# Gram matrices of a channel-attention kernel: high and low halves in one tile, diagonal cross products beside the diagonal, channel sums by running additions on GpSimd

### What does this kernel compute?

```python
x_ = x.reshape(B, C, Hd, DOWN, Wd, DOWN).mean(axis=(3, 5))
qk = conv1x1(x_, qk_w, qk_b).reshape(B, 2, nh, hd, Hd * Wd)
q, k = (qk[:, 0], qk[:, 1])
q = q / jnp.maximum(jnp.linalg.norm(q, axis=-1, keepdims=True), EPS)
k = k / jnp.maximum(jnp.linalg.norm(k, axis=-1, keepdims=True), EPS)
attn = jax.nn.softmax(jnp.einsum('bhdn,bhen->bhde', q, k) * temperature[None], axis=-1)
out = jnp.einsum('bhde,bhen->bhdn', attn, v).reshape(B, C, H, W)
return conv1x1(out, proj_w, proj_b)
# and around it:
x = x + _L0_conv_ref(_gn(x), ...)
```

### What does the change do?

`xT_hi` and `xT_lo` become halves of one tile `xT`, without columns of ones and zeros. One 512-column matmul makes hi\*hi of the first block row (columns 0 to 383) and, in the next 128 columns, hi\*lo of the first diagonal block; hi\*lo and lo\*hi of its remaining 256 columns follow. The third diagonal block takes hi\*hi and hi\*lo in one product of 2x128 columns. For these two diagonal blocks lo\*hi, the transpose of hi\*lo, is not computed: DVE adds half of hi\*hi to hi\*lo into a tile `diag`, which `gram_parts` reads. A Gram update has 7 matmuls in place of 9. The channel sums come from GpSimd, which adds each centred chunk into `pooled_sum`; DVE's pooling of chunk j waits for the addition of chunk j-2, and `partition_stats` reduces the sum. The small tiles `ones_col` and `own_head` change shape.

```diff
-        g_hi = sb("g_hi", [P, NT, CG], F32R)
-        g_lo = sb("g_lo", [P, NT, CG], F32R)
-        xT_hi = sb("xT_hi", [P, 2, CG], F32R)
-        xT_lo = sb("xT_lo", [P, 2, CG], F32R)
+        g_hi = sb("g_hi", [P, NT, C], F32R)
+        g_lo = sb("g_lo", [P, NT, C], F32R)
+        xT = sb("xT", [P, 2, 2 * C], F32R)
+        diag = sb("diag", [P, 2, P])
+        pooled_sum = sb("pooled_sum", [P, NT * PCH])
...
         def gram_parts(g):
-            gram_c = gram_b[:, CG - P:2 * CG - 3 * P]
-            return ((g[:, 0, 0:P], gram_a[:, 0:P], half_rstd), (g[:, 0, P:CG], gram_a[:, P:CG], rstd),
-                    (g[:, 1, P:2 * P], gram_b[:, 0:P], half_rstd), (g[:, 1, 2 * P:CG], gram_b[:, P:CG - P], rstd),
-                    (g[:, 2, 2 * P:C], gram_c[:, 0:P], half_rstd), (g[:, 2, C:CG], gram_c[:, P:CG - 2 * P], rstd))
+            return ((g[:, 0, 0:P], diag[:, 0, :], rstd), (g[:, 0, P:C], gram_a[:, P:C], rstd),
+                    (g[:, 1, P:2 * P], gram_b[:, 0:P], half_rstd), (g[:, 1, 2 * P:C], gram_b[:, P:2 * P], rstd),
+                    (g[:, 2, 2 * P:C], diag[:, 1, :], rstd))
...
+            def channel_sums_of(s):
+                for j in range(NCH):
+                    pool.wait_ge(centred, NCH * s.b + j + 1)
+                    if j == 0:
+                        wait_count(pool, channel_summed, s.b)
+                        nc.gpsimd.tensor_copy(pooled_sum[:, :], pooled[:, j % 2, :]).then_inc(chunk_summed, 1)
+                    else:
+                        pool.wait_ge(chunk_summed, NCH * s.b + j)
+                        nc.gpsimd.tensor_tensor(pooled_sum[:, :], pooled_sum[:, :], pooled[:, j % 2, :], ALU.add)\
+                            .then_inc(chunk_summed, 1)
+
+            for b in range(B):
+                channel_sums_of(fixed(b))
...
             def gram(s, c):
-                h, l = xT_hi[:, c % 2, :], xT_lo[:, c % 2, :]
+                h, l = xT[:, c % 2, 0:C], xT[:, c % 2, C:2 * C]
+                both = xT[:, c % 2, :].rearrange("p (v t n) -> p v t n", v=2, t=NT)
                 first, final = c == 0, c == NCH - 1
-                three_passes(gram_a[:, 0:CG], (h[:, 0:P], l[:, 0:P]), (h[:, 0:CG], l[:, 0:CG]), first, final)
-
-                three_passes(gram_b[:, 0:CG - P], (h[:, P:2 * P], l[:, P:2 * P]),
-                             (h[:, P:CG], l[:, P:CG]), first, final, skip=True)
-                three_passes(gram_b[:, CG - P:2 * CG - 3 * P], (h[:, 2 * P:3 * P], l[:, 2 * P:3 * P]),
-                             (h[:, 2 * P:CG], l[:, 2 * P:CG]), False, final, skip=True)\
-                    .then_inc(gram_done, 1)
+
+                nc.tensor.matmul(gram_a[:, :], h[:, 0:P], xT[:, c % 2, 0:4 * P], start=first, stop=False,
+                                 skip_group_check=True)
+                nc.tensor.matmul(gram_a[:, P:C], h[:, 0:P], l[:, P:C], start=False, stop=False, skip_group_check=True)
+                nc.tensor.matmul(gram_a[:, P:C], l[:, 0:P], h[:, P:C], start=False, stop=final, skip_group_check=True)
+
+                three_passes(gram_b[:, 0:2 * P], (h[:, P:2 * P], l[:, P:2 * P]), (h[:, P:C], l[:, P:C]),
+                             first, False, skip=True)
+
+                nc.tensor.matmul(gram_b[:, 2 * P:4 * P], h[:, 2 * P:C], both[:, :, 2, :], start=False, stop=final,
+                                 skip_group_check=True).then_inc(gram_done, 1)
...
             def gram_high(s):
+                act.wait_ge(diag_ready, 2 * s.b + 2)
...
-                    nc.scalar.activation(t_hi[:, buf, :, KQ:KQ + 2], g_hi[:, :, C:CG].bitcast(F32), ACT.Copy)
+                    nc.scalar.activation(t_hi[:, buf, :, KQ:KQ + 2],
+                                         channel_sums.unsqueeze(2).to_broadcast([P, NT, 2]), ACT.Copy, scale=rstd)
...
             def take_pool(s, j):
+                wait_count(dve, chunk_summed, NCH * s.b + j - 1)
...
             def partition_stats(s):
 
-                dve.wait_ge(gram_done, NCH * (s.b + 1))
-                link(nc.vector.tensor_reduce(two_sums, gram_b[:, KQ:KQ + P + 3:P + 2], AX.X, ALU.add))
-                nc.vector.scalar_tensor_tensor(out=all_sums, in0=gram_a[:, C:C + 1], scalar=1.0, in1=two_sums,
-                                               op0=ALU.mult, op1=ALU.add).then_inc(sums_read, 1)
+                dve.wait_ge(chunk_summed, NCH * (s.b + 1))
+                nc.vector.tensor_reduce(channel_sums, pooled_sum[:, :].rearrange("p (t n) -> p t n", t=NT), AX.X,
+                                        ALU.add).then_inc(channel_summed, 1)
+                dve.wait_ge(channel_summed, s.b + 1)
+                link(nc.vector.tensor_reduce(all_sums, channel_sums, AX.X, ALU.add))
 
                 dve.wait_ge(squares_taken, NCH * (s.b + 1))
                 link(nc.vector.tensor_reduce(all_squares, sum_squares, AX.X, ALU.add))
-                dve.wait_ge(sums_read, s.b + 1)
                 link(nc.vector.tensor_scalar(mv[:, 0:1], all_sums, 1.0 / (NT * NPOS), None, ALU.mult))
                 nc.vector.tensor_scalar(mv[:, 1:2], all_squares, 1.0 / (NT * HW), None, ALU.mult)\
                     .then_inc(stats_ready, 1)
                 links["stats"] = links["count"]
+
+                dve.wait_ge(gram_done, NCH * (s.b + 1))
+                for n, bank in enumerate((gram_a, gram_b)):
+                    last = nc.vector.tensor_copy(diag[:, n, :], bank[:, 3 * P:4 * P])
+                last.then_inc(diag_ready, 1)
+                dve.wait_ge(diag_ready, 2 * s.b + 1)
+                for n, (bank, half) in enumerate(((gram_a, 0), (gram_b, 2 * P))):
+                    last = nc.vector.scalar_tensor_tensor(out=diag[:, n, :], in0=bank[:, half:half + P], scalar=0.5,
+                                                          in1=diag[:, n, :], op0=ALU.mult, op1=ALU.add)
+                last.then_inc(diag_ready, 1)
...
             def gram_low(s):
+                dve.wait_ge(diag_ready, 2 * s.b + 2)
...
-                    nc.vector.tensor_copy(t_lo[:, buf, :, KQ:KQ + 2], g_lo[:, :, C:CG])
+                    nc.vector.scalar_tensor_tensor(out=t_lo[:, buf, :, KQ:KQ + 2],
+                                                   in0=channel_sums.unsqueeze(2).to_broadcast([P, NT, 2]), scalar=rstd,
+                                                   in1=t_hi[:, buf, :, KQ:KQ + 2].bitcast(F32),
+                                                   op0=ALU.mult, op1=ALU.subtract)
```

More of the change, by code:

```diff
@@ L63, in conv_attention_program @@
     XSLOTS = 2 * NCH
-    CG = C + 2
     KQ = 2 * P
@@ L112, in conv_attention_program @@
         ident = sb("ident", [P, P])
-        own_head = sb("own_head", [P, P])
+        own_head = sb("own_head", [P, P // HEAD])
         group_avg = sb("group_avg", [P, P])
         squares = sb("squares", [P, NT * CH], mybir.dt.bfloat16)
-        small = sb("small", [P, 100])
+        small = sb("small", [P, 103])
         st = work[:, 0:C].rearrange("p (b e) -> p b e", b=NT)
@@ L133, in conv_attention_program @@
         neg_shift = cols(2)
+        ones_col = cols(1)
+        channel_sums = cols(NT)
         chunk_sum = cols(1)
@@ L136, in conv_attention_program @@
         all_squares = cols(1)
-        two_sums = cols(1)
         all_sums = cols(1)
@@ L158, in conv_attention_program @@
         exp_sum = cols(3)
[L159 to L162, removed]
+        kq_bias = small[:, 97:103].rearrange("p (s b) -> p s b", s=2)
+        kq_bias_flat = small[:, 97:103]
+        assert cursor[0] <= 97
         small2 = sb("small2", [P, 15])
@@ L208, in conv_attention_program @@
         gram_done = sem("gram_done")
-        sums_read = sem("sums_read")
+        chunk_summed = sem("chunk_summed")
+        channel_summed = sem("channel_summed")
+        diag_ready = sem("diag_ready")
         stats_ready = sem("stats_ready")
@@ L347, in _ @@
                                     base=0, pattern=[[-1, P]], channel_multiplier=1).then_inc(consts_ready, 1)
[L349 to L352, removed]
+            masks = ((own_head[:, :], HEAD, MASKED, [[-HEAD, P // HEAD]], [[HEAD, P // HEAD]]),
+                     (group_avg[:, :].rearrange("p (k w) -> p k w", w=GP), GP, 0.0,
+                      [[-GP, P // GP], [0, GP]], [[GP, P // GP], [0, GP]]))
+            for v, width, fill, below, above in masks:
+                nc.gpsimd.affine_select(out=v, in_=v, compare_op=ALU.is_ge, fill=fill, base=0, pattern=below,
                                         channel_multiplier=1).then_inc(consts_step, 1)
             pool.wait_ge(consts_step, 5)
[L356 to L359, removed]
+            for v, width, fill, below, above in masks:
+                nc.gpsimd.affine_select(out=v, in_=v, compare_op=ALU.is_ge, fill=fill, base=width - 1, pattern=above,
                                         channel_multiplier=-1).then_inc(consts_ready, 1)
+            def channel_sums_of(s):
[10 more added lines that the diff above has]
+                channel_sums_of(fixed(b))
         @block.tensor
@@ L566, in _ @@
```

(17 more changed lines are left out.)

### What does the profiler show before the change?

One profiled execution on the slowest core, in us unless ns is written; L12 is line 12 of the kernel. 1 busy time (PEld: TensorE's weight loads), 2 busy tenths in 40 slices (PEclk: granted clock), 3 DMA queues, 4 the chain that ended last, 5 costly groups with the idle time before them and its releaser, 6 DMA issues.

```text
span 1481.7 us, 23447 instructions
## 1 busy us (share of the span) xinstructions
PE 1416.8 (96%) x8011; PEld 1242.5 (84%) x8011; DVE 978.8 (66%) x2222; ACT 882.1 (60%) x1456; POOL 2.6 (0%) x12
## 2 busy tenths in 40 slices
PE   3679999999999999999999999999999999999998
PEld 3668989888798988889888897988889888888887
DVE  5675676777666686666667666677766677666441
ACT  4546465666656566564756746566564756756464
POOL 0000000000000000000000000000000000000000
PEclk9779999999999999999999999999999999999999
DMA  9212344353434344343444434344343444432123
GB/s 319 86 43 93 121 151 146 131 171 136 162 110 152 137 160 166 114 166 112 152 149 143 164 120 151 125 154 171 126 152 109 149 150 158 167 123 107 65 107 128
DMA packets 105661, 205.47 MB, mean 139 GB/s; under 512 B 5936, under 2 KB 7088, under 8 KB 105520
## 3 DMA queue, kind: packets, MB, share of 16 engines
q1 hardware_dynamic: 104192, 201.35, 38.8%
q10 hardware_dynamic: 1328, 2.36, 0.5%
HBM read 103.03 MB, written 100.66 MB: 137 GB/s over the span
## 4 chain that ended last, share of the span: by engine, by line
PE 91%; DVE 4%; issue 2%; ACT 1%; DMA 1%; DVEq 0%; SPq 0%; ACTq 0%
PE main L367 17%; PE main L369 17%; PE main L368 17%; PE bank_d L369 3%; PE bank_d L368 3%; PE bank_d L367 3%; PE bank_f L368 3%; PE bank_f L369 3%; PE bank_f L367 3%; PE bank_f L411 3%; PE bank_c L367 2%; PE gram_b L369 2%; PE gram_b L368 2%; PE bank_c L369 2%; PE bank_c L368 2%
## 5 line engine op out<-in xcount | busy, mean ns | idle before, releaser
L621 ACT ACTIVATE staged<-main,small 128x512 f32<-128x512 f32 x384 | 263.7, 687 | 419.3 <-PE main L369 419.3
L367 PE MATMUL main<-x_hi,m_hi 128*128 128x512 f32 x1152 | 472.8, 410 | 2.8 <-issue 2.0
L369 PE MATMUL main<-x_hi,m_lo 128*128 128x512 f32 x1152 | 453.5, 394 | 0.0
L368 PE MATMUL main<-x_lo,m_hi 128*128 128x512 f32 x1152 | 451.7, 392 | 0.0
L811 DVE SCALAR_TENSOR_TENSOR x_lo<-xs,small,x_hi 128x1536 fp32r<-128x1536 f32 x128 | 232.6, 1818 | 191.8 <-ACT x_hi L610 191.3
L369 PEld LDWEIGHTS main<-x_hi,m_lo 128*128 128x128 f32 x1152 | 217.6, 189 | 48.8
L367 PEld LDWEIGHTS main<-x_hi,m_hi 128*128 128x128 f32 x1152 | 218.4, 190 | 43.8 <-issue 3.7
L368 PEld LDWEIGHTS main<-x_lo,m_hi 128*128 128x128 f32 x1152 | 218.8, 190 | 40.0
L824 DVE TENSOR_REDUCE pooled<-xs 128x384 f32<-128x1536 f32 x128 | 223.6, 1747 | 38.2 <-DMA xs<-x 25.8
L610 ACT ACTIVATE x_hi<-xs,small 128x1536 fp32r<-128x1536 f32 x128 | 201.2, 1572 | 0.0
L633 ACT ACTIVATE squares<-xs,small 128x1536 bf16<-128x1536 f32 x128 | 200.3, 1565 | 0.0
(11 more groups left out here) (188 smaller groups left out, 2362.9 us busy)
## 6 DMA issues: line engine op xcount, KB each, us to landing
xs<-x SPq DMA_DIRECT2D x128, 768.0 KB, 4.7
y<-staged SPq DMA_DIRECT2D x128, 768.0 KB, 3.8
xs<-L_conv_qk_w ACTq DMA_DIRECT2D x1, 1152.0 KB, 7.7
xs<-L_conv_v_w ACTq DMA_DIRECT2D x1, 576.0 KB, 11.4
xs<-L_conv_proj_w ACTq DMA_DIRECT2D x1, 576.0 KB, 13.7
small<-L_conv_temperature SPq DMA_DIRECT2D x4, 0.4 KB, 8.5
small<-L_conv_qk_b SPq DMA_DIRECT2D x2, 1.5 KB, 6.6
small<-L_conv_v_b SPq DMA_DIRECT2D x1, 1.5 KB, 5.0
```

The source lines that it names most:

```text
L367: nc.tensor.matmul(dst, lhs[0], rhs[0], start=start, stop=False, skip_group_check=skip)
L368: nc.tensor.matmul(dst, lhs[0], rhs[1], start=False, stop=False, skip_group_check=skip)
L369: return nc.tensor.matmul(dst, lhs[1], rhs[0], start=False, stop=stop, skip_group_check=skip)
L621: nc.scalar.activation(staged[:, j % 2, o, :], main_bank[u % 3][:, :], ACT.Identity, bias=bias[:, NT * s.parity + o:NT * s.parity + o + 1] ...
```

### What were the times without the change?

| what | value |
|---|---|
| time, median of 3 (lowest to highest) | 1478.54 us (1476.6 to 1480.4) |
| span of the profiled execution | 1481.7 us |
| mean granted TensorE clock in it | 0.981 of full speed |
| PE busy | 1416.8 us (96%), 8011 matmuls |
| DVE busy | 978.8 us (66%), 2222 instructions |
| ACT busy | 882.1 us (60%), 1456 instructions |
| POOL busy | 2.6 us, 12 instructions |
| chain that ended last: PE / DVE / issue | 91% / 4% / 2% |

### What was expected?

The prediction took PE, busy 96% of the span, to bound the kernel. From 1478.5 us it took off 25.5 for the shorter Gram updates and added 1 for DVE's work in the first image: 1454 us, range 1446 to 1463.

### Faster or slower?

Faster: a run takes 1.5% less time than it did.

The changed kernel takes 1454.20 us (median of 4, 1453.14 to 1454.48), the kernel before 1478.28 us in the same comparison (median of 4): a ratio of 0.9845, 95% interval 0.9826 to 0.9864, 24.1 us less.

What follows compares the result with a forecast made beforehand.

Steps and rivals of the forecast that it cites:

- PE bounds the kernel, so what an update saves is time: Gram updates between units: PE, busy 96% of the span, doesn't idle, so nearly all PE time saved shortens the kernel.
- A matmul of 130 columns costs nearly as much as one of 258: Gram update before: 0.28 us for three matmuls of 130 columns, 0.12 for each of 258; two whole matmuls go.
- 0.22 to 0.235 us saved per update: PE in one Gram update: 1.17 us before, 0.95 us after, so 0.22 to 0.235 us saved.
- 112 updates count, the 16 of images 0 and 1 do not: Of 128 Gram updates, 16 run ahead of the first unit, where PE often waits; 112 save 25 to 26 us.
- VectorE's new work on the diagonal blocks hides in a wait: After an image's last update: some 1.5 us of DVE copies and combinations fall into its 2.67 us wait for ACT.
- The allowance of 1 us for the first image: First image, where the chain is exposed: DVE's added diagonal-block work costs about 1 us.
- GpSimd keeps up with the channel sums, and may slow VectorE: GpSimd additions: no row to cost them; pooled chunks come several microseconds apart, so they should keep up, but may slow DVE.
- The way to slower that the forecast named: DVE's pooling held or slowed, PE losing 0.3 us on 120 chunks: 36 us back, near 1490 us; chance of slower 0.04.

### Why was the prediction right?

The forecast was 1454 us in a range of 1446 to 1463, from 1478.5; the changed kernel takes 1454.20 us against 1478.28, a ratio of 0.9845 (0.9826 to 0.9864).

The main cause is that PE does seven matmuls in each Gram update where it did nine. Where a 512-column main matmul follows, it is 1.46 us from the update's start to the second matmul behind it before and 1.18 us after. Put back, the two lo\*hi products of 128 columns cost 22.9 us in a pair of kernels that both make the group shift one unit later and differ in nothing else that bears on PE (1462.18 and 1485.07 us). In the changed kernel itself putting them back cost 14 us by the ratios and 17 by the medians (1471.61 us), while other stops shrank by about 7 us in the traces.

Point by point:

- *PE bounds the kernel, so what an update saves is time.* Right for seven of an image's eight updates. The one at unit 8 (of the 24 units of an image) shortened nothing: PE's next transposition of a chunk, at unit 9, hangs on ScalarE and VectorE (3.40 us from ScalarE's copy of a unit out of PSUM to it before, 3.36 after), and PE waits 0.22 us there in all 14 steps. The shorter the update, the longer this wait: 0.04 us with an update of 1.11 us, 0.15 with 0.995 and 0.22 with 0.94. 3.1 us of the gain went that way, and the forecast had it at none.
- *A matmul of 130 columns costs nearly as much as one of 258.* Right, and the step that carries the sum. The last product of 2x128 columns, split in two of 128, cost 0.10 us more for the same columns. The Trainium skill's page "TensorE: Matmul & The Clock Gate", section "LDWEIGHTS (loading the stationary operand)", puts a weight load at its columns over 1.2, in ns, 107 ns for 128; the spacing of 0.11 us in runs of 128-column matmuls, each with its load, agrees with it. The record of one load is longer, 0.19 us in the mean, but the loads overlap, so their spacing is what compares. An estimate by the page's figure: a matmul that streams for less than 107 ns leaves PE waiting for the next one's weights. That the weight load is what sets the floor is not shown here, since no run has a matmul without one.
- *0.22 to 0.235 us saved per update.* The term was sized too small: the time from an update's first matmul to the start of what follows fell by 0.235 us, but a short matmul also makes the one behind it 0.02 to 0.05 us longer, which the forecast's rows ended too early to show. It is 0.27 us in the mean, 30 us on 112 updates and not 25.
- *112 updates count, the 16 of images 0 and 1 do not.* The first unit began at 122.2 us before and at 115.3 to 117.2 us in the kernels with seven matmuls, at 119.8 to 121.8 in the others with nine. So some 5 us seem to have come from these 16 too, and 6.9 us between the two traces of before and after; this rests on the starts of one execution each.
- *VectorE's new work on the diagonal blocks hides in a wait.* Right: it takes 1.0 us and ends with 1.39 us of the wait for ScalarE left. The allowance of 1 us for the first image has no sign in the trace.
- *GpSimd keeps up with the channel sums, and may slow VectorE.* Both are so, and neither shows in the time: `x_lo`, VectorE's low part of the image, grew from 1818 to 1883 ns in the mean, and without the additions the kernel took 1453.79 us, ratio 0.9830 (0.9803 to 0.9856) against 0.9845 with them. The way to slower that the forecast named, 0.3 us lost on each chunk by a late pooling, did not come about.

So the mechanism was right, and that the number hit so closely is in part luck, because misses cancelled. In the two traces, from the first unit to the end, 30 us of slots were saved, 3.1 us went into the new wait and 2 us into longer stretches at the lower clock, and 23.8 us were left (1.5 us stays unexplained). With the 6.9 us by which the first unit began sooner that makes the 30.7 us between the two profiled executions; the medians differ by 24.1, since the profiled execution of before was a long one. Executions of one kernel differ that much: 16 of the kernel before took 1474.5 to 1484.0 us, the shortest at a mean granted clock of 0.988 and the longest at 0.981. Main matmuls at the lower clock numbered 35 in the changed kernel's profile, 26 before and 12 with the two products back. In these three profiles most come behind waits of 1.57 to 2.00 us at the shift product, which the change did not make, and other waits of 1.55 to 2.16 us were followed by none.

The channel sums on GpSimd, taken alone with nine matmuls kept, gave 1482.81 us, ratio 1.0018 (1.0004 to 1.0032). They pay only by what they permit: without the two columns for the sums the first block row and its cross product fill exactly the 512 columns of the tile `gram_a`.

### What carries over to other kernels?

Where each matmul brings its own weights of 128 columns, count matmuls as well as columns: here one of 128 cost 0.11 us and one of 256 0.12, so join narrow products that share their weights. Read a slot up to the second matmul behind the group, since a short matmul is partly paid by its successor. When PE gets faster, look at each place where its next step hangs on a chain of other engines between two of its own; there the saving stops, and moving one link of the chain (ScalarE's squares a unit earlier, the shift product a unit later) cost 3 to 8 us.

### What did the runs show of the hardware?

- The clock: after similar waits PE's main matmuls went on at 0.24 us (after 1.65 us, granted clock 1.00 in the 5 us around it) or at 0.43 us, seven in a row (after 1.84 us, granted clock 0.67). It was not the longer wait that brought the lower clock: one of 2.16 us was followed by no slow matmul, one of 1.57 us by a slow stretch. Comparing two kernels within 0.5% needs a count of such stretches first. The Trainium skill's page "TensorE: Matmul & The Clock Gate", section "What's actually happening", names two states, 1.2 and 2.4 GHz; the slots of 0.43 and 0.23 us agree.
- GpSimd and VectorE held each other up, as the timeline of both in the changed kernel shows:

```profile
949.97 1.02 POOL L370 TENSOR_TENSOR pooled_sum<-pooled_sum,pooled 128x384 f32<-128x384 f32 x1 [19.12 <-DVE pooled L862]
950.24 2.36 DVE L832 SCALAR_TENSOR_TENSOR x_lo<-xs,small,x_hi 128x1536 fp32r<-128x1536 f32 x1 [0.35 <-ACT x_hi L629]
959.89 1.81 DVE L832 SCALAR_TENSOR_TENSOR x_lo<-xs,small,x_hi 128x1536 fp32r<-128x1536 f32 x1
960.05 2.52 POOL L370 TENSOR_TENSOR pooled_sum<-pooled_sum,pooled 128x384 f32<-128x384 f32 x1 [9.07 <-DVE pooled L862]
```

Whichever began first kept its usual time (1.02 and 1.81 us); in these rows x_lo grew by 0.5 us and the addition by 1.5. The Trainium skill's page "SBUF — State Buffer", section "SBUF: two separate sides", has the two engines lock a shared pair of ports for a whole instruction where VectorE reads two operands from SBUF; this trace agrees for x_lo, which does. The pooling, which reads one, stayed at 1746 ns, though only six of its 128 overlapped an addition.
